# Reordering the prologue of a vision transformer layer: embedding, LoRA products and bias row

## The edit

In the load queues, the load of group 1's images is issued without waiting for `w_in`, and the two small tables of rows and positions no longer wait for the first images. On TensorE, the prologue has 25 fillers at its start instead of 5; the embedding of group 0 comes ahead of the four LoRA products of `w_in`; 6 fillers follow instead of 10; and the first tile of group 1 is embedded behind the turn of group 0 instead of half ahead of it and half behind it. The products for the LoRA part of `w_out` move into group 0, behind its second values, and the bias row moves into group 0, ahead of the first turn of probabilities. On VectorE, the positions and moments of group 0 come ahead of the sums that complete `w_in`, the low half of the embedding's weights comes ahead of the positions of group 1, and the completion of `w_out` and the addition of the bias row move into group 0.

```diff
--- before.py
+++ after.py
@@ -339,8 +339,8 @@
             sp.dma_start(x_sb[0][:], x[0]).then_inc(first_loaded, 16)
             sp.wait_ge(first_loaded, 32)
             sp.dma_start(w_in_sb[:], w_in).then_inc(w_in_loaded, 16)
+            sp.dma_start(x_sb[1][:], x[1]).then_inc(x_loaded[1], 16)
             sp.wait_ge(w_in_loaded, 16)
-            sp.dma_start(x_sb[1][:], x[1]).then_inc(x_loaded[1], 16)
             for dst, src in ((w_out_sb, w_out), (lora_out_sb, lora_out), (v_bias_sb, v_bias)):
                 sp.dma_start(dst[:], src).then_inc(lora_out_loaded, 16)
 
@@ -513,9 +513,10 @@
         @block.scalar
         def _(act):
             act.dma_start(lora_in_sb[:], lora_in).then_inc(lora_loaded, 16)
-            act.wait_ge(first_loaded, 32)
+            act.wait_ge(lora_loaded, 16)
             for dst, src in ((row_add_sb, row_add), (pos_sb, pos_rows)):
                 act.dma_start(dst[:], src).then_inc(embed_loaded, 16)
+            act.wait_ge(first_loaded, 32)
             for dst, src in ((ident32_sb, ident32), (q_bias_sb, q_bias), (k_bias_sb, k_bias), (k_sel_sb, k_sel),
                              (v_sel_sb, v_sel), (causal32_sb, causal)):
                 act.dma_start(dst[:], src).then_inc(attn_loaded, 16)
@@ -800,6 +801,22 @@
                                        w_out_sb[:, c, :], start=(c == 0), stop=(c == 1))
                 mm.then_inc(projected, 1)
 
+            def out_lora():
+
+                pe.wait_ge(lora_out_loaded, 16 * LORA_OUT_LOADS)
+                for c in range(2):
+                    mm = pe.matmul(turn_ps[0:AR, c * DIM:(c + 1) * DIM], lora_out_sb[:, c * AR:(c + 1) * AR],
+                                   lora_out_sb[:, 2 * AR:], start=True, stop=True)
+                mm.then_inc(out_lora_done, 1)
+
+            def bias_row():
+
+                pe.wait_ge(out_full, 2)
+                for c in range(2):
+                    mm = pe.matmul(att_ps[0:ODD, 0:DIM], v_bias_sb[:, c, :], w_out_sb[:, c, :], start=(c == 0),
+                                   stop=(c == 1))
+                mm.then_inc(bias_row_done, 1)
+
             def group(g):
                 if g > 0:
                     turn_prob(g - 1, PAIRS - 1)
@@ -808,6 +825,8 @@
                     weigh(g - 1, PAIRS - 1)
                 values(g, 0)
                 values(g, 1)
+                if g == 0:
+                    out_lora()
                 if g > 0:
                     if g >= 2:
                         pe.wait_ge(token_sum, g - 1)
@@ -823,6 +842,8 @@
                     embed_halves(g + 2, 0)
                 else:
                     keep_busy(9, work_ps[2])
+                if g == 0:
+                    bias_row()
                 turn_prob(g, 0)
                 if g + 2 < NG:
                     embed_halves(g + 2, 1)
@@ -867,36 +888,25 @@
                 keep_busy(4)
 
             pe.wait_ge(filler_ready, 1)
-            keep_busy(5)
+            keep_busy(25)
+            embed(0, 0)
+            embed(0, 1)
             pe.wait_ge(lora_loaded, 16)
             for kc in range(2):
                 for s in range(2):
                     pe.matmul(lora_ps[2 * kc + s][:, 0:288], lora_in_sb[:, kc * 128:(kc + 1) * 128],
                               lora_in_sb[:, 256 + s * 288:256 + (s + 1) * 288], start=True, stop=True)\
                         .then_inc(lora_done, 1)
-            embed(0, 0)
-            embed(0, 1)
-            keep_busy(10, turn_ps)
-            pe.wait_ge(h_ready, 1)
-            embed(1, 0, range(PK // 2))
+            keep_busy(6, turn_ps)
             pe.wait_ge(attn_loaded, 16 * ATTN_LOADS)
             turn(0, 0, 1)
-            embed(1, 0, range(PK // 2, PK))
-            pe.wait_ge(lora_out_loaded, 16 * LORA_OUT_LOADS)
-            for c in range(2):
-                mm = pe.matmul(turn_ps[0:AR, c * DIM:(c + 1) * DIM], lora_out_sb[:, c * AR:(c + 1) * AR],
-                               lora_out_sb[:, 2 * AR:], start=True, stop=True)
-            mm.then_inc(out_lora_done, 1)
+            pe.wait_ge(h_ready, 1)
+            embed(1, 0)
             pe.wait_ge(qkv_high, 2)
             pe.wait_ge(qkv_low, 2)
             keys(0)
             queries(0)
             embed(1, 1)
-            pe.wait_ge(out_full, 2)
-            for c in range(2):
-                mm = pe.matmul(att_ps[0:ODD, 0:DIM], v_bias_sb[:, c, :], w_out_sb[:, c, :], start=(c == 0),
-                               stop=(c == 1))
-            mm.then_inc(bias_row_done, 1)
             pe.wait_ge(mask_ready, 2)
             for g in range(NG - 1):
                 group(g)
@@ -1070,6 +1080,20 @@
                 low_halves2(n)
                 token_sums(n)
 
+            def full_out():
+
+                dve.wait_ge(out_lora_done, 1)
+                for c in range(2):
+                    dve.scalar_tensor_tensor(out=w_out_sb[:, c, :], in0=turn_ps[0:AR, c * DIM:(c + 1) * DIM],
+                                             scalar=LORA, in1=w_out_sb[:, c, :], op0=ALU.mult, op1=ALU.add)\
+                        .then_inc(out_full, 1)
+
+            def add_bias_row():
+
+                dve.wait_ge(bias_row_done, 1)
+                dve.tensor_tensor(w_out_sb[0:ODD, 0, :], att_ps[0:ODD, 0:DIM], w_out_sb[0:ODD, 0, :], ALU.add)\
+                    .then_inc(out_full, 1)
+
             def group(g):
                 if g >= 2:
                     second_turn_read(g - 2)
@@ -1078,6 +1102,8 @@
                 shift(g, 1)
                 copy_v(g, 1)
                 norm(g + 1, 0)
+                if g == 0:
+                    full_out()
                 if g > 0:
                     add_attention(g - 1)
                 sums(g, 0)
@@ -1088,6 +1114,8 @@
                 if g > 0:
                     aggregate(g - 1, 1)
                 low_halves(g + 1)
+                if g == 0:
+                    add_bias_row()
                 shift(g, 2)
                 if g > 0:
                     norm(g - 1, 1)
@@ -1127,12 +1155,12 @@
                     dve.scalar_tensor_tensor(out=w, in0=lora_ps[2 * kc + s][:, 0:288], scalar=LORA, in1=w,
                                              op0=ALU.mult, op1=ALU.add).then_inc(qkv_full, 1)
 
-            dve.wait_ge(w_in_loaded, 16)
-            full_rows(0)
             dve.wait_ge(pos_added, 1)
             add_positions(0)
             moments(0, 0)
             aggregate(0, 0)
+            dve.wait_ge(w_in_loaded, 16)
+            full_rows(0)
             full_rows(1)
 
             def qkv_low_half(kc):
@@ -1144,19 +1172,12 @@
             qkv_low_half(0)
             qkv_low_half(1)
             low_halves(0)
-            dve.wait_ge(out_lora_done, 1)
-            for c in range(2):
-                dve.scalar_tensor_tensor(out=w_out_sb[:, c, :], in0=turn_ps[0:AR, c * DIM:(c + 1) * DIM], scalar=LORA,
-                                         in1=w_out_sb[:, c, :], op0=ALU.mult, op1=ALU.add).then_inc(out_full, 1)
+            dve.wait_ge(tok_high, 1)
+            dve.scalar_tensor_tensor(out=tok_hl[:, 1, :, :], in0=tok_w_sb[:], scalar=SPLIT, in1=tok_hl[:, 0, :, :],
+                                     op0=ALU.mult, op1=ALU.subtract).then_inc(tok_low, 1)
             add_positions(1)
             moments(1, 0)
             aggregate(1, 0)
-            dve.wait_ge(bias_row_done, 1)
-            dve.tensor_tensor(w_out_sb[0:ODD, 0, :], att_ps[0:ODD, 0:DIM], w_out_sb[0:ODD, 0, :], ALU.add)\
-                .then_inc(out_full, 1)
-            dve.wait_ge(tok_high, 1)
-            dve.scalar_tensor_tensor(out=tok_hl[:, 1, :, :], in0=tok_w_sb[:], scalar=SPLIT, in1=tok_hl[:, 0, :, :],
-                                     op0=ALU.mult, op1=ALU.subtract).then_inc(tok_low, 1)
             dve.wait_ge(zeroed, ZEROED + 1)
             dve.wait_ge(attn_loaded, 16 * ATTN_LOADS)
             for g in range(NG - 1):
```

## The program it belongs to

```python
tokens = concat([cls, patches @ W + b], axis=1) + pos_table      # 64 x 37 x 192
y      = layernorm(tokens)
c      = y @ (w_in + 8 * (B_in @ A_in)) + b_in                   # q, k, v: 12 heads of 16
w      = q @ k.T, masked causally, softmax
h      = tokens + (w @ v) @ (w_out + 8 * (B_out @ A_out)) + b_out
scores = softmax(mean(layernorm(h), axis=1) @ Wg.T); the best of 3 experts is taken
out    = h + scores[best] * expert_best(layernorm(h))            # 192 -> 768, gelu, 768 -> 192
```

## Baseline

| what | before |
|---|---|
| time, median of 3 runs (lowest to highest) | 289.9 us (289.35 to 290.18) |
| time of the profiled execution | 291.14 us |
| span of that execution in the trace | 289.2 us |
| TensorE matmul busy | 275.9 us, 95% of the span |
| VectorE busy | 226.4 us, 78% |
| GpSimd busy | 180.2 us, 62% |
| ScalarE busy | 146.6 us, 51% |
| mean granted clock of TensorE | 0.994 |

### Profiler output for the unedited kernel

How to read it: one execution, slowest core, us unless ns; L and a number is a source line. 1 busy time by engine, 2 the same in 40 slices (tenths; PEclk the granted TensorE clock), 3 DMA queues, 4 the chain that set the end, 5 groups by cost and what they waited for, 6 DMA issues and landing times.

```text
span 289.2 us, 9242 instructions
## 1 busy us (share of the span) xinstructions
PE 275.9 (95%) x3398; PEld 227.8 (79%) x3398; DVE 226.4 (78%) x548; ACT 146.6 (51%) x334; POOL 180.2 (62%) x216
## 2 busy tenths in 40 slices
PE   8989899999999999999999999999989999999996
PEld 4877779898888979798979887864657788788885
DVE  0267739898998979798989897957789978987772
ACT  0244254756656565838484725323665546554330
POOL 0244634766767595757575735220588988889892
PEclk9999799999999999999999999999999999999999
DMA  4779803030120303030100010010012222232222
GB/s 178 231 253 419 243 15 121 1 95 27 44 81 7 115 2 118 5 118 5 26 2 25 1 26 3 2 42 0 5 48 75 58 67 62 62 77 63 60 58 64
DMA packets 13148, 21.00 MB, mean 73 GB/s; under 512 B 4106, under 2 KB 10582, under 8 KB 12850
## 3 DMA queue, kind: packets, MB, share of 16 engines
q1 hardware_dynamic: 9672, 17.56, 18.5%
q0 software_dynamic: 2160, 2.39, 3.5%
q10 hardware_dynamic: 1274, 0.48, 0.7%
HBM read 16.09 MB, written 4.31 MB: 71 GB/s over the span
## 4 chain that ended last, share of the span: by engine, by line
PE 51%; DVE 24%; ACT 10%; issue 8%; DMA 5%; DVEq 1%; ACTq 0%; POOL 0%; SPq 0%; POOLq 0%
PE turn_ps L952 7%; PE att_ps L952 6%; PE work_ps L938 5%; PE score_ps L938 5%; PE att_ps L791 4%; ACT k_x L543 4%; DVE row_max L1049 4%; PE work_ps L740 4%; DMA early<-in_x 4%; DVE v_bd L1039 3%; PE score_ps L761 3%; DVE row_sum L1061 3%; DVE prob L1054 2%; PE score_ps L681 2%; PE score_ps L753 2%
## 5 line engine op out<-in xcount | busy, mean ns | idle before, releaser
L414 POOL TENSOR_TENSOR prob<-prob,inv_sum 128x444 f32<-128x444 f32 x32 | 29.8, 933 | 43.5 <-DVE inv_sum L1066 43.5
L489 POOL DMA_INDIRECT staged<-h_rows,row_i x27 | 34.2, 1266 | 8.1 <-issue 6.9
L548 ACT ACTIVATE prob<-prob 128x444 f32<-128x444 f32 x32 | 18.3, 573 | 41.0 <-DVE prob L1054 41.0
L1251 DVE TENSOR_TENSOR early<-hid,early 128x333 f16<-128x333 f32 x54 | 33.4, 618 | 1.9
L1249 DVE CAST early<-hid 128x333 f16<-128x333 f32 x54 | 25.5, 472 | 9.3 <-ACT hid L657 8.6
L703 PE MATMUL work_ps<-tok_hl,x_room 128*128 128x192 f16 x324 | 31.1, 253 | 0.0
L740 PE MATMUL work_ps<-qkv_hl,xn_room 128*128 128x192 f16 x320 | 30.1, 246 | 0.5 <-DVE v_bd L1039 0.5
L703 PEld LDWEIGHTS work_ps<-tok_hl,x_room 128*128 128x128 f16 x324 | 28.4, 101 | 0.2
L952 PE MATMUL turn_ps<-w_hl,early 128*128 x252 | 26.0, 247 | 1.9 <-DVE early L1251 1.4
L740 PEld LDWEIGHTS work_ps<-qkv_hl,xn_room 128*128 128x128 f16 x320 | 26.1, 98 | 1.8 <-DVE v_bd L1039 0.7
L435 POOL TENSOR_TENSOR x_room<-early,x_room 128x1332 f16<-128x1332 f32 x9 | 24.5, 2717 | 3.4 <-ACT x_room L569 3.4
(11 more groups left out here) (136 smaller groups left out, 588.0 us busy)
## 6 DMA issues: line engine op xcount, KB each, us to landing
early<-in_x SPq DMA_DIRECT2D x11, 666.0 KB, 4.4
staged<-in_w SPq DMA_DIRECT2D x1, 2304.0 KB
out<-staged SPq DMA_DIRECT2D x75, 30.0 KB
staged<-in_w SPq DMA_DIRECT2D x1, 1728.0 KB
h_rows<-h SPq DMA_DIRECT2D x10, 144.0 KB
early<-in_tok_w SPq DMA_DIRECT2D x1, 576.0 KB, 4.0
early<-in_w_in SPq DMA_DIRECT2D x1, 576.0 KB, 4.2
staged<-h_rows,row_i POOLq DMA_INDIRECT x27, 3.6
```

What stands on the lines that cost most here:

```text
L414: pool.tensor_tensor(pr, pr, inv_sum[i % 2][:].unsqueeze(2).broadcast_to([128, HEADS, TOK]), ALU.mult).then_inc(prob_ready, 1)
L489: pool.indirect_dma_start(h_slot[:, t, :], None, h_rows[:], bass.IndirectOffsetOnAxis(ap=row_i[:, t:t + 1], axis=0), bounds_check=ROWS - 1 ...
L1251: dve.tensor_tensor(hl, hid[m % 2][:], hh, ALU.subtract).then_inc(hid_low, 1)
```

## Timing with the edit

The edit hardly moved the run time (-0.27%).

The kernel after the change took 289.06 us (median; 288.81 to 290.33) against 289.91 us before (289.35 to 290.44). The ratio is 0.9973, with a 95% interval of 0.9962 to 0.9984: faster by 0.3%, about 0.8 us, where 1.8 us was forecast.

The account below looks back on a forecast made before the run. Until the first scores a chain through TensorE was taken to bind, then VectorE and TensorE in turns; 1.1 + 0.4 - 0.8 + 1.4 = 2.1 us at best, 0.7 without the clock, 1.8 taken: 288.1 us, range 286.8 to 289.8.

Parts of the forecast that it names:

- the forecast's own sum without the clock: Prologue and group 0: the forecast gain if the granted clock still drops, 0.7 us, against 2.1 us at best.
- The first embedding ends 1.1 us earlier: Prologue, TensorE: behind the 25 fillers the embedding runs at full speed, two times 2.11 us instead of 5.68.
- The end of the 25 fillers: Prologue, TensorE: fillers start at 1.2 us, take 5.8 us at full speed, and end near 8 us.
- The first scores begin 1.1 us earlier: End of prologue: earlier embedding, output products and bias row (0.86 us) gone, LoRA's products moved; together 1.1 us earlier.
- 0.4 us from the low half on VectorE: VectorE: the row maximum no longer waits behind the 1.34 us low half, which fits earlier; about 0.4 us gained.
- 0.8 us lost to the bias row in group 0: Group 0, TensorE: the bias row returns before the first turn of probabilities, where TensorE is busy; 0.8 us lost.
- The third shift: Group 0: it waits for the bias row, some 2 us later, but its probabilities are wanted only at the next group's start.
- 1.4 us from the clock: Group 0, TensorE: less idle time keeps the clock up; embedding at 31.20 takes 1.65 instead of 3.09 us; chance 0.65.

## Review

### Why the prediction was right in direction and wrong in size

**The main cause.** The forecast gain of 1.8 us held a term of 1.4 us, at a chance of 0.65, for a clock that would no longer fall in group 0. In the median execution it does not fall to begin with. Of 35 timed executions of the kernel before, 31 had a mean granted clock of 0.999 or 1.000 and took 289.26 to 291.09 us; only four had 0.994, as the profiled one had, and took 291.40 to 292.64 us (where in them the clock fell, no trace shows). The profiled execution of the kernel before took 291.14 us, 1.2 us above the median of 289.91; in it the granted clock was at 0.50, the 1.2 GHz level, from about 31.2 to 34.6 us, behind a stretch in which TensorE was 0.21 to 0.56 us busy in each microsecond. Profiled again, the same kernel went through the same wait (1.35 us) at a clock of 1.00, and took 14.92 us from the scores of group 0 to those of group 1 instead of 16.57. With six fillers in that idle time and nothing else changed it took 290.24 us against 290.25, ratio 0.9997 (0.9977 to 1.0018). So the fall costs 1.65 us where it happens, and the medians hardly hold it; the change could not win it back from them. What remains is the forecast's own sum without the clock, 0.7 us, against a measured 0.8 us (0.3%, interval 0.16 to 0.38%); that these two agree is in part luck, as the first step shows. Weighted by its own chance, the clock's term would have made the forecast gain 1.6 us (0.7 + 0.65 * 1.4), not 1.8.

**Step by step.**

- *The first embedding ends 1.1 us earlier.* Wrong. The end of the 25 fillers was put at 8 us and came at 9.54 (1.20 + 8.34): until 6.72 us their weight loads came 0.43 us apart, and only then about 0.21. The embedding then ran at full speed, 4.06 us, and ended at 13.44 us, against 13.09 to 14.54 us in four traces with the old order: 0.35 us earlier on average. With the new order of loads, fillers and embedding alone, and the output products, bias row and low half in their old places, the kernel was slower, ratio 1.0036 (1.0008 to 1.0064): 2.12 us of embedding and 0.90 us of output products then stand between the turn and the keys, and five of its 12 executions lost 1 us or more at a mean clock of 0.988 to 0.994.
- *The first scores begin 1.1 us earlier.* The size was near (0.93 us against the first trace of the kernel before: 24.43 to 23.50; 1.82 and 1.20 against two others with its prologue), the source mostly another: against the first trace the keys began at the same time (19.60 and 19.57), and from keys to scores it was 3.93 us instead of 4.83, for the bias row is gone from there. The prediction had named the output products and bias row as leaving that stretch, but derived the number from the embedding.
- *0.4 us from the low half on VectorE.* Right: from scores to the turn of group 1 it was 6.02 us instead of 6.36.
- *0.8 us lost to the bias row in group 0.* Right: from the turn to the first turn of probabilities it was 2.78 us, and 1.90 us in the second profile of the kernel before, whose clock was up too: 0.88 us. The third shift was put 2 us later; counted from the scores of group 0 it began 0.43 us later (9.98 against 9.55), and it cost nothing that shows: scores to scores grew by 0.61 us (15.53 against 14.92), of which 0.88 less 0.34 on VectorE explains all but 0.07.
- *1.4 us from the clock.* Wrong for the metric: it set one execution's loss against a median. In the profiled pair 3.09 us did become 1.65, but the unchanged kernel took 1.65 us as well when profiled again, so that pair does not show that the change keeps the clock up. In the kernel after, five of nine timed executions had a mean clock of 0.994, though they took no more than 0.1 us longer by medians. The table beside the profile had the warning, a profiled execution above the highest of the timed ones.

**What the gain is made of.** Leaving the fall of the clock out of the first profile, three traces of the unchanged prologue and group 0 (one of them with the six fillers) begin the keys at 19.60, 20.49 and 19.87 us, 19.99 on average; after the change it is 19.57: 0.42 us. The bias row gives 0.90 us in front of the scores, and group 0 takes 0.61 us back. That is 0.71 us, an estimate from few traces whose keys lie up to 0.89 us apart, beside the measured 0.8. In it the bias row's move is worth next to nothing (0.90 won, 0.88 lost); what stays is 0.42 us from the earlier keys and 0.34 from the low half. No run moves the low half or the bias row alone. With the output products, bias row and low half moved and the old order kept, the same sum gives 0.29 us (0.90 less 0.61); the kernel gained 0.43 us by medians, 290.25 to 289.82, ratio 0.9974 (0.9954 to 0.9994). That interval holds the whole gain of the change as well, so the times do not show what the new order adds.

### What to carry to other kernels

Set the profiled execution's own time against the timed ones before its rows are priced: what only an execution above the median shows, such as a clock fall, is to be weighted by how often it happens (here in about four of 35 executions), and not only by its length. Moving work of 0.9 us out of a serial prologue into a group is a gain only by the difference of the two places; here the bias row gave 0.90 us and took back 0.88. A product moved off TensorE's list helps only where TensorE, not VectorE, is what the next step waits for: with the old order kept, the keys waited 0.71 us for VectorE after the output products had left.

### What the runs showed of the hardware

The moment at which TensorE comes to full speed varies between executions of the same instructions. The first embedding, always begun at 7.58 us behind the same fillers and LoRA products, took 5.51, 5.68, 6.69 and 6.96 us in four traces of kernels with the old prologue. The Trainium skill, page "TensorE: Matmul & The Clock Gate", section "Part 1: The HAM clock gate (the "warmup" mystery)", says that this point is run-variable, with differing numbers of slow matmuls for one kernel. The four durations agree with it. In the two traces with 25 fillers the embedding took 4.06 us, and the fillers ahead of it 8.34 and 8.49 us: it ran at full speed throughout, at the price of a start 1.80 and 1.95 us later.

A later fall of the clock varies between executions too. Behind the same wait of 1.36 and 1.35 us before the turn, the granted clock fell to 0.50 in one profiled execution of the unchanged kernel and stayed at 1.00 in the other.

VectorE's low half of the embedding's weights took 1.34 us in its old place (begun at 25.39 us in the kernel before) and 2.44 us in its new one, where a copy on GpSimd runs; timeline of the kernel after:

```profile
19.37 1.31 POOL L428 COPY xn_room<-xn_room 128x1332 f16<-128x1332 f16 x1 [2.82 <-DVE xn_room L1026]
...
19.45 2.44 DVE L1176 SCALAR_TENSOR_TENSOR tok_hl<-early,tok_hl 128x1152 f16<-128x1152 f32 x1 [0.23 <-ACT tok_hl L622]
```

The copy ends at 20.68 us, and 1.21 us later VectorE is done: nearly its whole duration alone. The Trainium skill, page "SBUF — State Buffer", section "SBUF: two separate sides", says that VectorE with two inputs in SBUF and GpSimd hold a shared pair of ports for a whole instruction, and the later one waits. The trace agrees. It cost nothing here, since the instruction ended at 21.89 us and VectorE then waited 1.82 us for the embedding of group 1.
